# Expert weights folded in the last step of the first attention, x in four pieces, a layer norm in four parts

## The edit

The three groups of expert folds leave the preparation and are done in the last step of the first attention, where no next row is prepared. x is loaded in four pieces; the layer norm of its first eight rows is worked out in the preparation, that of the other 24 by GpSimd at the start of the first attention. The fills of `q_slots`, `k_groups`, `v1` and `peak_rows` go from GpSimd to VectorE, into the preparation, and ScalarE takes the high parts of the scaled weights. The load of the masks goes to the start of the first feed-forward part. At the start of the masked attention k and v of the first set come before its turned x and its q, in four banks of their own. GpSimd does each set's layer norm there in four parts with four subtractions after each.

```diff
+                    + [("turn", n) for n in range(G, NT)])
...
+                for c in range(4):
+                    at = slice(8 * c, 8 * c + 8)
+                    sp.dma_start(xs[:, at, :], x[at, :, :].rearrange("b s d -> s b d")).then_inc(x_loaded[c], 16)
+                for c in range(2):
+                    load_ctx(sp, ctx_in, c, c, ctx_loaded)
...
-                for i, w in enumerate((wq1, wk1, wv1, wo1)):
-                    sp.dma_start(att1_s[:, i, :], w).then_inc(mats_loaded, 16)
+                sp.dma_start(wg_s[:, :], wg).then_inc(small_loaded, 16)
...
+                act.dma_start(wv0_s[:, :], wv0).then_inc(vo_loaded, 16)
+                act.dma_start(wo0_s[:, :, :], wo0.rearrange("(c p) d -> p c d", p=P)).then_inc(vo_loaded, 16)
...
+                for i, w in enumerate((wq1, wk1, wv1, wo1)):
+                    act.dma_start(att1_s[:, i, :], w).then_inc(mats_loaded, 16)
...
+                act.wait_ge(taken_hi, PLACE["turn", ROWS] + 1)
+                act.wait_ge(scales_ready, 3)
+                for to, w, by in scaled():
+                    act.activation(to[:, 0], w, ACT.Copy, scale=by).then_inc(gained_hi, 1)
                 for n in range(BB, NT):
                     take_hi(("turn", n))
-                for n in range(G, FOLDS):
-                    take_hi(("fold", n))
...
+                pool.wait_ge(stats_ready, 8)
+                layer_norm(pool, 0, 0, 0, 8)
+                pool.wait_ge(ln_ready[0], 1)
...
-                pool.wait_ge(stats_ready, B)
-                layer_norm(pool, 0, 0, 0, B)
...
+                dve.memset(q_slots[:, :, :, :, :, :], 0.0).then_inc(c_blank, 1)
+                dve.memset(k_groups[:, :, :, :, :], 0.0).then_inc(c_blank, 1)
+                dve.memset(v1[:, :, :, 0, :, D1:D1 + 1], 1.0).then_inc(c_blank, 1)
+                dve.memset(v1[:, :, :, 1, :, D1:D1 + 1], 0.0).then_inc(c_blank, 1)
+                dve.memset(peak_rows[:, :, :], 0.0).then_inc(c_blank, 1)
...
+                for c in range(4):
+                    dve.wait_ge(x_loaded[c], 16)
                     for j in range(8):
-                        dve.bn_stats(stat[:, bass.ds(8 * i + j, 1), :], xs[:, bass.ds(8 * i + j, 1), :])\
-                           .then_inc(stats_ready, 1)
+                        dve.bn_stats(stat[:, 8 * c + j, :], xs[:, 8 * c + j, :]).then_inc(stats_ready, 1)
...
+                for n, (to, w, by) in enumerate(scaled()):
...
-                for n in range(G, FOLDS):
-                    take_lo(("fold", n))
...
-                pe.wait_ge(taken_hi, PLACE["turn", NT - 1] + 1)
-                for which in range(3):
-                    at = PLACE["fold", G + 4 * which]
-                    pe.wait_ge(up_loaded[which], 16)
-                    free(at + 3)
-                    fold_experts(which, [bank[(at + q) % 8] for q in range(4)])
-
                 free(len(JOBS))
+                pe.wait_ge(taken_hi, PLACE["turn", ROWS] + 1)
                 pe.matmul(bank[len(JOBS) % 8][0:1, 0:P], bv_col, att1_s[:, 3, :], start=True, stop=True).then_inc(bias_done, 1)
-
...
+                layer_norm(pool, 0, 1, 8, B - 8)
...
+                def hi_experts(which):
+                    for n in range(4 * which, 4 * which + 4):
+                        act.wait_ge(e_filled, n + 1)
+                        to, src = expert_targets(n)
+                        act.activation(to[0], src, ACT.Copy).then_inc(e_hi, 1)
...
+                    if after == 0:
+                        hi_experts(0)
                     if after >= 1:
                         hi_t(a, ap, 3)
                     exps(b, 3)
+                    if after == 0:
+                        hi_experts(1)
...
                 step(B - 1, 1, after=0)
+                hi_experts(2)
...
+                def lo_experts(which):
+                    for n in range(4 * which, 4 * which + 4):
+                        dve.wait_ge(e_hi, n + 1)
+                        to, src = expert_targets(n)
+                        dve.tensor_tensor(to[1], src, to[0], ALU.subtract).then_inc(e_lo, 1)
...
+                    if after == 0:
+                        lo_experts(0)
...
+                    if after == 0:
+                        lo_experts(1)
...
+                dve.wait_ge(ln_ready[0], 2)
...
+                lo_experts(2)
...
+                def fold_experts(which):
+
+                    pe.wait_ge(up_loaded[which], 16)
+                    ahead(pe, e_hi, 4 * which)
+                    ahead(pe, e_lo, 4 * which)
+
+                    def of(q, i):
+                        to = bank[q][:, i * P:(i + 1) * P]
+                        rows = slice(32 * q, 32 * q + R)
+                        if which == 2:
+                            e, c = 4 * (i // C) + q, i % C
+                            return (to, w2_s[:, e, c * P:(c + 1) * P], a2_s[rows, i // C, c * P:(c + 1) * P],
+                                    bb2_T[rows, i // C, :])
+                        w, a, bT = ((w1_s, a1_s, bb1_T), (w3_s, a3_s, bb3_T))[which]
+                        return to, w[:, 4 * i + q, :], a[rows, i, :], bT[rows, i, :]
+
+                    for q in range(4):
+                        for i in range(4):
+                            to, w, _, _ = of(q, i)
+                            pe.matmul(to, w, ident[:, :], start=(i == 0), stop=False, is_transpose=True)
+                    for i in range(4):
+                        for q in range(4):
+                            to, _, a, bT = of(q, i)
+                            last = pe.matmul(to, a, bT, start=False, stop=(i == 3))
+                            if i == 3:
+                                last.then_inc(e_filled, 1)
 
...
+                    if after == 0:
+
+                        pe.wait_ge(lora_loaded, LORA)
+                        pe.wait_ge(proj_lo, 6 * B)
+                        pe.wait_ge(peakT_lo, B)
+                        fold_experts(0)
...
+                    if after == 0:
+                        fold_experts(1)
...
+                    if after == 0:
+                        fold_experts(2)
...
+        lora.close()
+        masks = sb("masks", [P, B, P], I32)
...
+                    sp.dma_start(masks[:, :, :], mask.rearrange("b q k -> q b k")).then_inc(masks_loaded, 16)
...
+            def unit(kind, n):
+                if isinstance(n, int) and n == 0:
+                    return {"k": 1, "v": 2, "turn": 3, "q": 4}[kind]
+                return 4 * n + {"turn": 1, "q": 2, "k": 3, "v": 4}[kind]
+
+            def unit_bank(kind, n):
+                if isinstance(n, int) and n == 0:
+                    return bank[{"k": 4, "v": 5, "turn": 0, "q": 6}[kind]]
+                return MISC
...
                     for n in range(SETS):
+                        if n == 0:
+                            groups(n, n % 2)
                         slots(n, n % 2)
-                        groups(n, n % 2)
+                        if n > 0:
+                            groups(n, n % 2)
...
+                    def layer_norm_part(s, part):
+
+                        at, const, n = bass.ds(T * s, T), slice(0, T), 3
+                        if part == 0:
+                            wait_beside(pool, c_stat, T * s + T)
+                            even, odd = (stat[:, at, 3 * i + 1] for i in range(2))
+                            pool.tensor_tensor(mean[:, at], even, odd, ALU.add)
+                            pool.tensor_tensor(spread[:, at], even, odd, ALU.subtract)
+                            pool.tensor_tensor(var[:, at], stat[:, at, 2], stat[:, at, 5], ALU.add).then_inc(sums_ready[n], 1)
+                        elif part == 1:
+                            wait_beside(pool, sums_ready[n], s + 1)
+                            pool.tensor_tensor(mean[:, at], mean[:, at], half[:, const], ALU.mult)
+                            pool.tensor_tensor(spread[:, at], spread[:, at], half[:, const], ALU.mult)
+                            pool.tensor_tensor(var[:, at], var[:, at], one_in_p[:, const], ALU.mult).then_inc(scaled_ready[n], 1)
+                        elif part == 2:
+                            wait_beside(pool, scaled_ready[n], s + 1)
+                            pool.tensor_tensor(spread_sq[:, at], spread[:, at], spread[:, at], ALU.mult)
+                            pool.tensor_tensor(var[:, at], var[:, at], eps[:, const], ALU.add).then_inc(parts_ready[n], 1)
+                        else:
+                            layer_norm_scale(pool, n, s, T * s, T)
+
+                    for n in range(2 * G + T * G):
                         group(n, n % G)
-                    with pool.Fori(1, SETS) as s:
-                        for n in range(3 * G):
-                            group(T * G * s + n, n % G)
-                        wait_beside(pool, c_stat, T * s)
-                        layer_norm(pool, 3, s - 1, T * s - T, T)
-                        for n in range(3 * G, T * G):
-                            group(T * G * s + n, n % G)
```

(167 more changed lines are left out.)

34 lines of the change are left out of this document (5 added, 29 removed).

## The program it belongs to

```python
x = x + tanh(g_xattn[0]) * attention0(layernorm(x), ctx, ctx)        # 16 heads of 64, softmax
x = x + tanh(g_ffn[0])   * ffn0(layernorm(x))                        # sigmoid(xr W_r) * (relu(xk W_k)^2 W_v)
x = x + tanh(g_xattn[1]) * attention1(layernorm(x), ctx, ctx, mask)  # 16 heads of 8, softmax, mask
x = x + tanh(g_ffn[1])   * ffn1(layernorm(x))                        # 8 experts, top 2, silu(h1) * h3
# every expert matrix has a low-rank part: h = x W^T + (x A^T) B^T + b
```

## The kernel as it stood

| | |
|---|---|
| median of 3 runs | 1085.95 us (1085.68 to 1086.36) |
| profiled execution, its own time | 1088.3 us |
| span of its profile | 1086.5 us |
| TensorE busy | 959.6 us (88%) |
| VectorE busy | 814.7 us (75%) |
| ScalarE busy | 657.4 us (61%) |
| GpSimd busy | 579.8 us (53%) |
| mean granted TensorE clock | 0.945 |

### One profiled run, no edit

One profiled execution on the slowest core, in us unless ns is written; L12 is line 12 of the kernel. 1 busy time (PEld: TensorE's weight loads), 2 busy tenths in 40 slices (PEclk: granted clock), 3 DMA queues, 4 the chain that ended last, 5 costly groups with the idle time before them and its releaser, 6 DMA issues. The chain is left out here.

```text
span 1086.5 us, 34590 instructions
## 1 busy us (share of the span) xinstructions
PE 959.6 (88%) x12036; PEld 674.0 (62%) x12081; DVE 814.7 (75%) x2017; ACT 657.4 (61%) x1313; POOL 579.8 (53%) x874
## 2 busy tenths in 40 slices
PE   3579999999999999968369999988759999999997
PEld 3557777877777778746225555555436666666665
DVE  5668888888888888846448777776547877778775
ACT  3346676767676777635227666676626666666664
POOL 4444555555555554542616767777725555555554
PEclk8679999999999999988769999999859999999999
DMA  7520000000000000000000000000000000000000
GB/s 199 143 69 13 13 10 10 10 10 10 10 12 12 10 10 10 7 1 1 0 25 17 17 16 10 11 16 16 2 1 2 11 11 10 3 6 10 10 11 11
DMA packets 36801, 21.03 MB, mean 19 GB/s; under 512 B 20422, under 2 KB 32252, under 8 KB 36732
## 3 DMA queue, kind: packets, MB, share of 16 engines
q1 hardware_dynamic: 35116, 18.85, 6.6%
q10 hardware_dynamic: 1616, 1.25, 0.4%
HBM read 12.74 MB, written 2.10 MB: 14 GB/s over the span
## 5 line engine op out<-in xcount | busy, mean ns | idle before, releaser
L640 POOL TENSOR_TENSOR prob_lo<-prob,prob_hi 128x512 f16<-128x512 f32 x128 | 148.1, 1157 | 182.8 <-ACT prob_hi L679 182.8
L1758 POOL TENSOR_TENSOR g_s<-g,g_s 128x512 f16<-128x512 f32 x128 | 145.6, 1158 | 141.4 <-ACT g_s L1791 141.3
L1329 POOL TENSOR_TENSOR pr_lo<-pr,pr_hi 128x512 f16<-128x512 f32 x128 | 143.9, 1156 | 77.4 <-ACT pr_hi L1372 77.4
L1890 DVE SCALAR_TENSOR_TENSOR g<-bank,cols,silu 128x512 f32<-128x512 f32 x128 | 94.0, 747 | 43.2 <-ACT silu L1784 22.3
L678 ACT ACTIVATE prob<-bank 128x512 f32<-128x512 f32 x128 | 76.3, 596 | 81.7 <-PE bank L914 81.1
L1784 ACT ACTIVATE silu<-bank,cols 128x512 f32<-128x512 f32 x128 | 86.9, 684 | 59.5 <-PE bank L116 58.5
L114 PE MATMUL bank<-xcT,qk 128*128 128x128 f16 x512 | 94.7, 223 | 11.5 <-DVE v_s L762 7.6
L1371 ACT ACTIVATE pr<-bank 128x512 f32<-128x512 f32 x128 | 80.5, 629 | 38.0 <-PE bank L1593 38.0
L1791 ACT ACTIVATE g_s<-g 128x512 f16<-128x512 f32 x128 | 79.8, 628 | 33.3 <-DVE g L1890 21.5
L114 PE MATMUL bank<-zT,up 128*128 128x512 f16 x256 | 98.2, 383 | 0.0
L116 PE MATMUL bank<-zT,up 128*128 128x512 f16 x256 | 98.0, 383 | 0.0
(11 more groups left out here) (287 smaller groups left out, 3326.7 us busy)
## 6 DMA issues: line engine op xcount, KB each, us to landing
ctx_in<-ctx SPq DMA_DIRECT2D x32, 64.0 KB, 1.8
ctxT<-xcT SPq DMA_DIRECT2D x32, 64.0 KB, 2.0
q_slots<-q_all SPq DMA_DIRECT2D x32, 64.0 KB, 1.9
x_out<-acc SPq DMA_DIRECT2D x8, 256.0 KB, 2.3
w_s<-L_ffn_W SPq DMA_DIRECT2D x1, 1024.0 KB, 11.3
k_groups<-k_all SPq DMA_DIRECT2D x32, 32.0 KB, 1.9
wq_s<-L_xattn_w_q SPq DMA_DIRECT2D x1, 512.0 KB, 4.0
wk_s<-L_xattn_w_k SPq DMA_DIRECT2D x1, 512.0 KB, 5.1
```

The source lines that it names most:

```text
L640: pool.tensor_tensor(prob_lo[:, par, :], prob[:, par, :], prob_hi[:, par, :], ALU.subtract).then_inc(problo_done, 1)
L1329: pool.tensor_tensor(pr_lo[:, g, :], pr[:, g, :], pr_hi[:, g, :], ALU.subtract).then_inc(c_lo, 1)
L1758: pool.tensor_tensor(g_s[:, e % 2, c, 1, :], g32[:, c, :], g_s[:, e % 2, c, 0, :], ALU.subtract).then_inc(g_lo, 1)
L1890: dve.scalar_tensor_tensor(out=g32[:, c, :], in0=H3B[c][:, :], scalar=b3_col[:, C * e + c:C * e + c + 1], in1=silu[:, c, :], op0=ALU.add, ...
```

## Expected

The prediction took preparation to end with the issue of its loads and TensorE's idle time in the first attention's tail to hold 6 us of folds: 1086 - 15 - 1.5 + 6 - 6 - 2 = 1067 us, range 1058 to 1077.

## On the chip

New time over old: 0.9949, so faster.

The changed kernel takes 1081.25 us (median of 5, 1078.68 to 1081.33) against 1086.28 us of the kernel before on the same chip: a ratio of 0.9949, with a 95% interval of 0.9935 to 0.9964. That is 5 us where 19 had been forecast, and outside the range of 1058 to 1077 us.

The account below looks back on a forecast made before the run.

Parts of the forecast that it names:

- the return of the expert folds: Last step of the first attention: about 10 us of TensorE work come back, 6 us free, 6 us counted back.
- the 6 us of free room: First attention's tail: TensorE idle 3.1 and 6.5 us, about 3 us of it unusable behind the last output; 6 us free.
- The end of the preparation: Preparation: without the folds it ends with the issue of the loads, near 35 us instead of 50.2, 15 us less.
- The start of the first attention without GpSimd's fills: Start of the first attention: GpSimd's blank-filling, beside which a VectorE normalization took 5.69 us, leaves; estimated 1.5 us less.
- The masked attention: Masked attention: layer norm parts fit between GpSimd's subtractions, 6 us less; its start comes some 2 us earlier.
- its start: Start of the masked attention: waits for k_groups transfers, issued until 555.0 us; with the slots last, some 2 us earlier.
- The loss of 1.2 us per set: Masked attention: TensorE busy 8.36 us in the layer-norm slice against 9.54 before it; 8 us in seven sets, 6 counted.
- The way to the other side: Folds serialize with evictions (15 us back), preparation waits 5 us longer, layer-norm parts gain nothing: about 1089 us; slower: 0.04.

## Looking back

### Why the prediction was wrong

The prediction had the kernel faster and each place named rightly, but the sum was 14 us too low: 1067 us forecast, 1081.25 us measured, against 1086.28 us before. One term failed.

The term that failed is the return of the expert folds (each 16 transposes and 32 low-rank matmuls). The prediction took about 10 us of TensorE work in the last step of the first attention, called 6 us of it free because TensorE stood idle there, and counted 6 us back, somewhat more than the 4 that this leaves. The tail, from the last normalization of the first attention to the first of the feed-forward part, grew by 24.4 us, from 45.1 to 69.5 us. That is the main cause of the small gain: with the folds alone put back into the preparation the kernel took 1071.39 us, and the tail was 44.7 us. The work itself was sized rightly. What failed is the 6 us of free room, of which 2 to 3 us were there, and what stood at nothing in the sum: the waits for the folds' evictions and the clock. By the rows of the trace the 24.4 us are made up like this (the shares are read from rows and not each tested by a run):

- 9.1 us are three folds at full clock, 3.0 us each.
- 1.8 us come off, as that much is hidden: TensorE's gaps in the tail are short waits of a chain (scores, exponentials, subtraction, product with v, normalization, output), and the folds fill three of them, of 0.28, 0.54 and 0.94 us. Where the waits were shortened and the clock was held, the tail was still 14.4 us longer than in the kernel before.
- 9.8 us are waits of 3.96 and 5.82 us ahead of the second and third fold. The three folds share four PSUM banks, where the preparation had rotated eight, and the evictions that free them stood behind attention work on ScalarE and VectorE. With the second fold's evictions taken earlier, the second wait fell to 0.37 us, the tail by 7.3 us (some 2 us of it beyond the wait, as the third fold ran at the higher clock), and the kernel took 1072.28 us. What more banks would have saved was not run.
- 2.4 us are a longer wait ahead of the last output, 3.55 us where it had been 1.16: the third fold's evictions stand ahead of that output's on VectorE. It was 3.55 us in every run with the folds in this step, and no run moved those evictions.
- 4.0 us are the clock in the folds. Behind the first wait the granted clock fell from 1.00 to 0.50 (2.4 to 1.2 GHz), and the second and third fold took 4.4 and 5.7 us.
- The remaining 0.9 us fit the attention work that also ran at the lower level: with TensorE kept busy by throw-away matmuls in the two waits ahead of the folds, the clock stayed at 1.00 there and the tail fell by 5.4 us, near these two parts' 4.9.

The Trainium skill, "TensorE: Matmul & The Clock Gate", section "HAM oscillation — how this bites in real kernels", tells of waits for DMA between bursts of matmuls that send the clock back to its lower level, so that each next burst starts slowly; the trace agrees, here with waits for evictions: the third fold took 5.7 us, the first, ahead of the waits, 3.0 us.

The other terms:

- The end of the preparation was forecast 15 us earlier, bound by the issue of the loads; the first attention began 16.4 us earlier, with the last issue ending at 33.7 us and the first normalization at 34.1 us. Right.
- The start of the first attention without GpSimd's fills was put at 1.5 us; the stretch to its last normalization got 3.1 us shorter. The mechanism is seen in one row: a VectorE normalization of 5.69 us beside GpSimd's fill takes 0.40 us now. The Trainium skill, "SBUF — State Buffer", section "SBUF: two separate sides", says that VectorE and GpSimd share one pair of ports that one of them holds for a whole instruction; the trace agrees, as that normalization had ended with the fill, at 58.1 and 58.0 us.
- The masked attention was forecast 8 us shorter, 6 from the layer norm in parts and 2 from its start; it was 11.3 us shorter. The mechanism was right: TensorE's waits between 600 and 736 us fell from 11.3 to 1.0 us, and with the layer norm in one piece again the stage took 251.9 us (251.6 before the change) and the kernel 1092.30 us. The size was off. The loss of 1.2 us per set had been read rightly: 28.2 us per set became 26.9 in the five sets between the third and the last fill of the mask, 6.2 us in all. Left out was the stretch behind that fill, 57.1 us before and 53.4 us after, and 57.2 us with the layer norm in one piece. The start gave about 1 us, not 2.

The way to the other side that the prediction named, folds that serialize with their evictions, is what came, by more than it had priced (15 us). The move of the folds was a loss by itself: putting them back made the preparation 17.7 us longer and the tail 24.8 us shorter. The masked attention's 11.3 us kept the kernel faster all the same.

The 1.1 us in the experts is not explained: no code there was changed.

### What to carry to other kernels

Idle time at the end of an in-order chain is little room for extra work (here under 3 us of 9): price the work near its full length there, and add the waits for its own buffers and the waits that its evictions bring to the chain behind it. Before moving work into such a tail, count the banks it had and the banks it finds, and see where each engine's order puts the evictions that free them. Short serial work among an engine's evenly paced tasks can be worth cutting into parts: with the layer norm in one piece the kernel here took 11 us more (1092.30 against 1081.25 us).

### What the runs showed of the hardware

Two waits of TensorE, 9.8 us together, cost 5.4 us more through the clock: behind the first, of 3.96 us, the granted clock fell from 1.00 to 0.50, and holding it with throw-away matmuls made the tail 5.4 us shorter with the order of the work unchanged. VectorE filled `q_slots` (128x8192 f16) in 3.47 us, as 128x4096 uint32, where GpSimd had taken 7.17 us:

```profile
4.58 3.47 DVE L439 MEMSET q_slots<- 128x4096 uint32 x1 [0.80 <-issue]
```

The masked attention took 240.3 and 240.5 us in some traces and 237.8 to 238.3 us in others with the same code in it. The granted clock between 560 and 770 us was 0.98 in the changed kernel's trace and 0.99 in the other of the slower ones, 0.99 in one of the faster and 1.00 in the other three, so differences of 2 us between single traces are not to be read as effects.
